# A four-block transformer kernel: tokens loaded first and the zero fill later, one token list less before the first expert, and a last expert that ends tile by tile

## The diff under test

At the beginning, the first tokens are loaded by ScalarE's queue ahead of its weights; the 12 MB of zero fill, and four small copies of the context's values (`cv`, so far issued by ScalarE at tile 3), move behind the other loads on SyncE's queue. ScalarE loads a function table by a dummy activation, splits the weights first and then scales the tokens; the context's products move behind the projection of tile 0, and the statistics of token groups 1, 2 and 3 go into the loop over tiles. In the selection, each of the four `v_l` cuts waits for the end of a round; the second expert's list moves behind the first rows, its matmuls behind the second slice of expert 0; the rows of expert 0 are waited for tile by tile; and the table of the Gelu is loaded by a dummy activation ahead of the first rows. The last expert runs its second layer tile by tile, each tile in a bank of its own, and each is finished and scattered alone.

```diff
@@ -484,7 +493,6 @@
             def load_tokens(g):
                 sp.dma_start(x[:, g * GT:(g + 1) * GT, :], x_tiled[:, g * GT:(g + 1) * GT, :]).then_inc(s[f"x_in{g}"], 16)
-            load_tokens(0)
             sp.dma_start(xc[:], ap["ctx"]).then_inc(s["consts"], 16)
             sp.dma_start(lnx_g[:], ap["lnx_g"]).then_inc(s["consts"], 16)
             sp.dma_start(lnx_b[:], ap["lnx_b"]).then_inc(s["consts"], 16)
@@ -495,15 +503,22 @@
             load_tokens(1)
             load_tokens(2)
             load_tokens(3)
+            sp.dma_start(wo[:], ap["wo0"]).then_inc(s["wo_in"], 16)
             sp.dma_start(bo[:], ap["bo0"].partition_broadcast(P)).then_inc(s["wo_in"], 16)
+            sp.dma_start(gate_w[:], ap["gate0"]).then_inc(s["gw_in"], 16)
+            sp.dma_start(gate1_w[:], ap["gate1"]).then_inc(s["gw_in"], 16)
+
+
+            sp.wait_ge(s["c_dve"], 8)
+            for bb in range(B):
+                for half in range(2):
+                    sp.dma_start(cv[half * C:(half + 1) * C, bb].bitcast(F32), v[bb * C:(bb + 1) * C, KT - 1].bitcast(F32)).then_inc(s["ctx_in"], 16)
             sp.wait_ge(s["zero_s"], 1)
             for part in (rows[0:ROUTED * P], results[0:ROUTED * P]):
                 sp.dma_start(part.rearrange("(n p) d -> p n d", p=P),
                              zeros[:].unsqueeze(1).broadcast_to((P, ROUTED, D))).then_inc(s["zeroed"], 16)
-            sp.dma_start(gate_w[:], ap["gate0"]).then_inc(s["gw_in"], 16)
-            sp.dma_start(gate1_w[:], ap["gate1"]).then_inc(s["gw_in"], 16)
             sp.wait_ge(s["qkv_s"], B * BT)
             sp.dma_start(w_raw[:, 0:FGU], ap["experts0"][0][:, 0:FGU]).then_inc(s["shared_in"], 16)
             attention_done(sp)
...
+            pool.wait_ge(s["c_pool"], 1)
+            pool.tensor_tensor(crs[:], crs[:], neg_half[:, 0:1], ALU.pow).then_inc(s["c_pool"], 1)
             low_tokens(0)
             low_tokens(1)
-            for g in range(2, GROUPS):
-                inverse_group(0, g, 1.0 + LN_EPS, LN_EPS * LN_EPS)
-            pool.wait_ge(s["c_dve"], 6)
-            pool.tensor_scalar(cms[:], cms[:], 1.0 / HD, RMS_EPS ** 2, ALU.mult, ALU.max).then_inc(s["c_pool"], 1)
-            pool.wait_ge(s["c_pool"], 3)
-            pool.tensor_tensor(cms[:], cms[:], neg_half[:, 0:H], ALU.pow).then_inc(s["c_pool"], 1)
+            inverse0(1)
             for b in range(B):
                 if b:
@@ -620,6 +632,13 @@
                     reciprocal_rms(n)
                     if j + 2 < BT:
                         low_tokens(n + 2)
+                    if n == 0:
+                        pool.wait_ge(s["c_dve"], 6)
+                        pool.tensor_scalar(cms[:], cms[:], 1.0 / HD, RMS_EPS ** 2, ALU.mult, ALU.max).then_inc(s["c_pool"], 1)
+                        pool.wait_ge(s["c_pool"], 3)
+                        pool.tensor_tensor(cms[:], cms[:], neg_half[:, 0:H], ALU.pow).then_inc(s["c_pool"], 1)
+                    if n in STATISTICS:
+                        inverse0(STATISTICS[n])
                     if n == 2:
                         pool.wait_ge(s["wsp_h"], 3)
                         pool.tensor_tensor(wo_l[:], wo[:], wo_h[:].bitcast(F32), ALU.subtract).then_inc(s["wsp_l"], 1)
...
@@ -753,19 +772,22 @@
             pool.dma_start(out_tiled, x[:]).then_inc(s["sadd"], 16)
+
             for c in range(CUTS):
                 cols = slice(c * CUT, (c + 1) * CUT)
                 pool.wait_ge(s["vs_hs"], c + 1)
+                pool.wait_ge(s["r1"], R1_GATES + PER_ROUND * (c + 1))
                 pool.tensor_tensor(v_l[0][:, cols], v_raw[:, cols], v_h[0][:, cols].bitcast(F32), ALU.subtract).then_inc(s["vs_ls"], 1)
             def gather(e):
                 pool.wait_ge(s["found_s"], 2 * (e + 1))
                 for t in range(CT):
+                    landed = s[f"got{t}"] if e == 0 else s[f"ga{e % 2}"]
                     pool.indirect_dma_start(
                         out=gathered[e % 2][:, t, :], out_offset=None, in_=rows1,
                         in_offset=bass.IndirectOffsetOnAxis(ap=tokens[:, e, t:t + 1], axis=0),
-                        bounds_check=T - 1, oob_is_err=False).then_inc(s[f"ga{e % 2}"], 16)
+                        bounds_check=T - 1, oob_is_err=False).then_inc(landed, 16)
             pool.wait_ge(s["row1"], (GROUPS + 1) * 16)
             gather(0)
@@ -776,8 +798,8 @@
                     pool.wait_ge(s["gval_s"], e + 1)
                     gather(e + 2)
                 pool.wait_ge(s["sadd"], 16 + e * (CT * 16))
-                pool.wait_ge(s["ys1"], 1 + (e + 1) * CT)
                 for t in range(CT):
+                    pool.wait_ge(s["ys1"], 1 + e * CT + t + 1)
                     pool.indirect_dma_start(
                         out=out, out_offset=bass.IndirectOffsetOnAxis(ap=tokens[:, e, t:t + 1], axis=0),
                         in_=ye1[:, t, :], in_offset=None, bounds_check=T - 1, oob_is_err=True,
...
@@ -789,9 +811,9 @@
             def copy(o, i, name, n=1):
                 act.activation(o, i, ACT.Copy).then_inc(s[name], n)
+            act.dma_start(x[:, 0:GT, :], x_tiled[:, 0:GT, :]).then_inc(s["x_in0"], 16)
             act.dma_start(wkvx[:], ap["wkvx"]).then_inc(s["ctx_in"], 16)
             act.dma_start(wqkv[:], ap["wqkv"]).then_inc(s["wq_in"], 16)
-            act.dma_start(wo[:], ap["wo0"]).then_inc(s["wo_in"], 16)
             def tokens_scaled(n):
...
@@ -832,20 +854,25 @@
                 cols = slice(n % BT * P, (n % BT + 1) * P)
                 act.activation(kT[:, :, 0, cols], heads(7), ACT.Identity, bias=zeros[:, 0:1], scale=k_gain[:]).then_inc(s["kh_s"], 1)
+            act.wait_ge(s["zero_s"], 1)
+            act.activation(shift[:, 0:1], zeros[:, 0:1], ACT.Identity, bias=zeros[:, 0:1], scale=zeros[:, 0:1])
+            act.wait_ge(s["ctx_in"], 16)
+            copy(wkvx_h[:], wkvx[:], "wsp_h")
+            act.wait_ge(s["wq_in"], 16)
+            copy(wqkv_h[:], wqkv[:], "wsp_h")
             act.wait_ge(s["consts"], 7 * 16)
             tokens_scaled(0)
-            act.wait_ge(s["ctx_in"], 16)
-            copy(wkvx_h[:], wkvx[:], "wsp_h")
             tokens_high(0)
-            act.wait_ge(s["wq_in"], 16)
-            copy(wqkv_h[:], wqkv[:], "wsp_h")
+            tokens_scaled(1)
+            tokens_high(1)
             act.wait_ge(s["c_dve"], 5)
             copy(ch[:], cf[:], "c_act")
-            tokens_scaled(1)
-            tokens_high(1)
-            act.wait_ge(s["c_pe"], 2)
...
@@ -860,6 +887,8 @@
                     values_high(n)
                     if j + 2 < BT:
                         tokens_high(n + 2)
+                    if n == 0:
+                        context_squares()
                     if n == 1:
                         act.wait_ge(s["wo_in"], 32)
                         copy(wo_h[:], wo[:], "wsp_h")
@@ -867,12 +896,6 @@
                         act.wait_ge(s["c_pe"], 3)
                         act.activation(kT[:, :, 0, CTX0:], heads(6), ACT.Identity, bias=zeros[:, 0:1],
                                        scale=k_gain[:]).then_inc(s["c_act"], 1)
-                    if n == 3:
-
-                        act.wait_ge(s["c_dve"], 8)
-                        for bb in range(B):
-                            for half in range(2):
-                                act.dma_start(cv[half * C:(half + 1) * C, bb].bitcast(F32), v[bb * C:(bb + 1) * C, KT - 1].bitcast(F32)).then_inc(s["ctx_in"], 16)
                     if j >= 2:
                         queries_high(n - 2)
                         keys_high(n - 2)
@@ -1200,6 +1223,7 @@
             for _ in weights_high(0, 0):
                 pass
             act.wait_ge(s["b_in"], 32)
+            act.activation(shift[:, 0:1], zeros[:, 0:1], ACT.Gelu, bias=zeros[:, 0:1])
             rows_high(0)
             with act.Fori(0, E // 2 - 1) as p:
                 for side in range(2):
...
             dve.tensor_scalar(xcn[:], xc[:], cmv[:, 0:1], crs[:], ALU.subtract, ALU.mult).then_inc(s["c_dve"], 1)
             dve.scalar_tensor_tensor(out=k_gain[:], in0=qk_col[:, 0:1], scalar=HD ** -0.5, in1=qk_col[:, 1:2],
                                      op0=ALU.mult, op1=ALU.mult).then_inc(s["gain_s"], 1)
-            dve.wait_ge(s["x_in1"], 16)
-            statistics(0, 1, x)
+            dve.wait_ge(s["wsp_h"], 2)
+            dve.tensor_tensor(wqkv_l[:], wqkv[:], wqkv_h[:].bitcast(F32), ALU.subtract).then_inc(s["wqk_l"], 1)
             dve.wait_ge(s["c_pe"], 1)
             for k in range(KX):
                 dve.tensor_scalar(cf[:, k, :], psum[0:PX, 6, k * P:(k + 1) * P], lnx_g[:, k:k + 1], lnx_b[:, k:k + 1],
                                   ALU.mult, ALU.add).then_inc(s["c_dve"], 1)
-            dve.wait_ge(s["wsp_h"], 1)
-            dve.tensor_tensor(wkvx_l[:], wkvx[:], wkvx_h[:].bitcast(F32), ALU.subtract).then_inc(s["mask_s"], 1)
-            dve.wait_ge(s["wsp_h"], 2)
-            dve.tensor_tensor(wqkv_l[:], wqkv[:], wqkv_h[:].bitcast(F32), ALU.subtract).then_inc(s["wqk_l"], 1)
```

(112 more changed lines are left out.)

## The computation

```python
x = x + attention0(context, layernorm(x), mask)   # keys and values from 64 context rows and all tokens; 4 heads
x = x + mixture0(layernorm(x))                    # a shared FFN, and 2 of 8 experts for each token
x = x + attention1(layernorm(x), context)         # keys and values from the context alone
x = x + mixture1(layernorm(x))                    # each of 8 experts chooses its 512 best tokens:
    S = sigmoid(xt @ Wg).T
    G, I = top_k(S, 512)                          # per expert
    hid = gelu(xt[I] @ W1 + b1)
    out[I] += (hid @ W2 + b2) * G
```

## Baseline

| What | Value |
|---|---|
| Time, median of 3 runs | 1134.38 us (1131.78 to 1135.12) |
| Time of the profiled execution | 1138.09 us |
| Span in the trace | 1136.5 us |
| TensorE busy | 970.7 us (85% of the span) |
| VectorE / ScalarE / GpSimd busy | 739.1 / 558.1 / 428.5 us |
| 30 to 77 us: VectorE, GpSimd busy; granted clock | 33.47, 28.14 us; 0.82 |
| 77 to 200 us (attention): TensorE busy; granted clock | 120.74 us; 0.97 |
| 897 to 920 us: TensorE busy; granted clock | 5.86 us; 0.50 |
| Squares of tile 0 (ScalarE) begin | 30.02 us |
| First and last gather of expert 0 are issued from | 908.31, 912.26 us and on |
| Second layer's products of the last expert | 1105.49 to 1116.30 us |
| First of its four scatters is issued | 1119.87 us |

### Profiler output for the unedited kernel

The page is one execution under the profiler, slowest core; times in us unless marked ns, Lnnn a source line. Parts: engine busy times, 40 slices in busy tenths (PEclk is TensorE's granted clock), DMA queues, the critical chain, the costliest instruction groups (busy, mean ns, idle before and its releaser), DMA issues.

```text
span 1136.5 us, 19541 instructions
## 1 busy us (share of the span) xinstructions
PE 970.7 (85%) x6718; PEld 896.1 (79%) x6719; DVE 739.1 (65%) x1690; ACT 558.1 (49%) x1260; POOL 428.5 (38%) x437
## 2 busy tenths in 40 slices
PE   2769999779999799999999999995783169999993
PEld 1658999658899789999999999994662158898993
DVE  5578888387988756644434433346897758877770
ACT  2538778356777653324444444432793043444530
POOL 3640111260532401763303333317754027444632
PEclk9879999898999999999999999998797579999997
DMA  9800000010000040231323323113118014454421
GB/s 331 275 1 1 2 1 1 1 52 1 1 1 2 1 146 10 103 120 32 122 107 115 115 78 133 61 56 96 42 53 281 19 39 126 117 169 130 120 30 18
DMA packets 44823, 88.33 MB, mean 78 GB/s; under 512 B 7122, under 2 KB 37906, under 8 KB 42450
## 3 DMA queue, kind: packets, MB, share of 16 engines
q0 software_dynamic: 10896, 36.84, 11.5%
q1 hardware_dynamic: 27666, 43.38, 11.2%
q10 hardware_dynamic: 6192, 7.21, 1.9%
HBM read 56.68 MB, written 30.21 MB: 76 GB/s over the span
## 4 chain that ended last, share of the span: by engine, by line
PE 71%; DVE 12%; ACT 5%; POOL 5%; issue 3%; DMA 2%; ACTq 0%; DVEq 0%; POOLq 0%; SPq 0%
PE psum L1970 40%; PE psum L2235 9%; PE psum L2486 7%; PE psum L2094 4%; PE psum L2221 3%; POOL rms L601 2%; DVE reached L1849 2%; PE psum L2075 1%; DVE dup L1253 1%; DVE hot L1900 1%; DMA xb<-expert_rows 1%; PE psum L2112 1%; ACT p L1115 1%; DVE pT_l L1382 1%; DVE neg_main L1374 1%
## 5 line engine op out<-in xcount | busy, mean ns | idle before, releaser
L1613 DVE TENSOR_TENSOR hT_l<-psum,hT_h 128x384 fp32r<-128x384 f32 x108 | 53.1, 491 | 122.8 <-ACT hT_h L790 122.1
L633 POOL TENSOR_TENSOR oT_l<-oT,oT_h 128x256 fp32r<-128x256 f32 x32 | 23.4, 731 | 213.0 <-ACT oT_h L790 213.0
L1970 PE MATMUL psum<-w_h,xbT_h 128*128 128x320 f32 (+1 forms) x304 | 101.1, 333 | 1.0 <-issue 0.9
L1970 PE MATMUL psum<-w_l,xbT_h 128*128 128x320 f32 (+1 forms) x304 | 98.2, 323 | 0.0
L1970 PE MATMUL psum<-w_h,xbT_l 128*128 128x320 f32 (+1 forms) x304 | 98.1, 323 | 0.0
L2235 PE MATMUL psum<-w_h,hT_h 128*128 128x256 f32 x324 | 94.1, 290 | 1.6 <-DVE hT_l L1613 1.6
L2235 PE MATMUL psum<-w_l,hT_h 128*128 128x256 f32 x324 | 91.8, 283 | 0.0
L781 POOL DMA_INDIRECT y<-ye,tokens x32 | 57.5, 1798 | 87.0 <-DVE ye L1959 79.7
L1382 DVE TENSOR_TENSOR pT_l<-psum,pT_h 128x512 fp32r<-128x512 f32 x128 | 84.3, 679 | 5.9 <-ACT pT_h L790 5.8
L665 POOL TENSOR_TENSOR w_l<-w_raw,w_h 128x4352 fp32r<-128x4352 f32 x8 | 77.3, 9661 | 24.7 <-ACT w_h L790 24.6
L790 ACT ACTIVATE pT_h<-psum 128x512 fp32r<-128x512 f32 x128 | 69.7, 602 | 27.5 <-PE psum L2094 27.3
(11 more groups left out here) (410 smaller groups left out, 3202.1 us busy)
## 6 DMA issues: line engine op xcount, KB each, us to landing
w_raw<-in_experts POOLq DMA_DIRECT2D x8, 2176.0 KB, 8.9
v_raw<-in_experts SPq DMA_DIRECT2D x8, 2048.0 KB, 8.4
expert_rows<-zeros SPq DMA_DIRECT2D x1, 6144.0 KB, 22.7
expert_results<-zeros SPq DMA_DIRECT2D x1, 6144.0 KB, 40.5
xb<-expert_rows SPq DMA_DIRECT2D x39, 128.0 KB, 2.0
expert_results<-y_sb ACTq DMA_DIRECT2D x38, 128.0 KB, 1.7
x<-in_x SPq DMA_DIRECT2D x4, 512.0 KB, 8.2
token_rows<-xn SPq DMA_DIRECT2D x4, 512.0 KB, 3.3
```

The lines of the kernel that those rows point to most:

```text
L1613: dve.tensor_tensor(hT_l[:, 3 * c:3 * c + whole, :], psum[:, 5 + c, 0:whole * P].rearrange("p (k c) -> p k c", k=whole), hT_h[:, 3 * c:3 * ...
L1970: last = pe.matmul(o, l, r, start=n == 0, stop=n == len(pairs) - 1)
```

## Expected

Serial chains bound three stretches, TensorE the untouched bulk between. Beginning 11, selection 7.5 and end 7.2 us sum to 25.7 us, taking 1134.4 to 1109 us; range 1102 to 1118 us.

## Timing with the edit

New time over old: 0.9767, so faster.

The changed kernel took 1107.67 us (median of 4, 1105.65 to 1109.93) against 1133.95 us: ratio 0.9767, 95% interval 0.9747 to 0.9787, 26.3 us less. It lies in the forecast range, 1.3 us from the forecast of 1109 us.

What follows compares the result with a forecast made beforehand.

Steps and rivals of the forecast that it cites:

- Beginning, start to attention: Start to attention: earlier first projection and ScalarE no longer held back, less time given back in the loop; net 11 us.
- Weight cuts paced to the rounds: Selection: GpSimd's `v_l` cuts slowed `cand` and `base`; started with a round's count, a cut ends within it; 3.5 us.
- Rows of the first expert, tile by tile, second list later: Before expert 0: first gather about 1.3 us shorter, three transposes hidden by taking tiles as they land; 3.5 us.
- Gelu table, less the list's products inside an expert: Selection and expert 0: the table's 1.28 us goes, the list's matmuls inside expert 0 cost 0.6 us.
- Last expert tile by tile: End: only one tile remains behind the last product, fourth scatter issued at 1118.2 instead of 1125.45 us; net 7.2 us.
- a first projection at about 15 us: Beginning: tokens first on their queue, weights split at once, context's products behind tile 0; projection 11.5 us earlier than 26.52.
- ScalarE's free queue: Beginning: copies of context values held ScalarE back 3.94 us; on SyncE's queue they cost nothing.
- the statistics moved into the loop: Loop over tiles: statistics, normalization and context sums load nearly full VectorE and GpSimd; 4.5 us given back.
- Slower by a low clock: First attention: clock stays at 0.75 to 0.82, 123 us become 159, kernel 1145 us; chance of slower 0.02.

## Looking back

### Why the prediction was right, and which terms were off

**Main cause.** The kernel lost time in three serial stretches and the change shortened all three; the TensorE-bound bulk between them gave nothing back that can be seen: the gains of the stages add up to the 26.3 us of the whole. The largest is the beginning: attention starts at 65 us instead of 75. Applied alone, the beginning gave 1124.5 us, the selection 1125.6 us and the end 1126.9 us, each against 1135.7 us in runs beside them.

| Term, us less | Forecast | Measured |
|---|---|---|
| Beginning, start to attention | 11 | 9.8 (means of three profiled runs each: 76.6, 74.2, 73.1 and 63.9, 65.3, 65.2 us, the last with the copies back on ScalarE ahead of the zero fill) |
| Weight cuts paced to the rounds | 3.5 | 3.8 |
| Rows of the first expert, tile by tile, second list later | 3.5 | 3.3 |
| Gelu table, less the list's products inside an expert | 0.7 | 1.8 to 2 (the whole stage of the experts) |
| Last expert tile by tile | 7.2 | 7.0 |
| Sum | 25.7 (the selection's terms add up to 7.7, and 7.5 went into the sum) | 25.7 to 25.9; the times gave 26.3 |

**Beginning.** It was forecast that a first projection at about 15 us would save 11.5 us, ScalarE's free queue 3.9 us, and that the statistics moved into the loop would give back 4.5 us. Measured: the projection began at 16.33 us, 10.2 us earlier; the constants, not the tokens, arrived last (10.58 us). The kernel before was the latest of three traces with the old beginning; over three traces of each kind, the squares of tile 0 came 9.2 us earlier (29.35 to 20.11 us). What remained came close to the forecast. From those squares to attention it took 43.9 to 46.6 us with the old beginning, 41.0 with only the loads moved, and 43.8 to 45.2 us with the whole of it: some 4 us gained with the loads and copies and 3 to 4 given back in the loop. How the two share it rests on the single trace with the loads alone, and part of it may be the clock (1.00 from 40 to 60 us in that trace, 0.81 and 0.84 in two with the whole beginning). With only the transfers moved, the kernel took 1129.7 us (5 to 6 us less), so by subtraction about half of the beginning's gain is the order of the engines' programs, which was not run alone: weights split while the tokens are on the way, and the context's products behind tile 0 instead of ahead of it.

**The copies: right size, reason incomplete.** The forecast took the 3.94 us that ScalarE stood still as the price of issuing four copies there. It was the price of issuing them against 12 MB of zero fill: with copies back on ScalarE and the zero fill early, attention started at 68.2 us, ScalarE stood 4.01 us, and the kernel took 1114.8 us; with copies on ScalarE and the zero fill behind them, ScalarE stood 1.37 us, attention started at 65.2 us, and the kernel took 1108.0 us, no slower than the change. So the later zero fill alone removes the cost. Whether moving the copies to SyncE alone would, with the zero fill still early, was not tried; the change makes both moves.

**Selection.** That GpSimd's cuts stretched two one-element operations to 1.81 and 2.26 us, and would not if each began with a count, held: both took 0.16 us and the count kept its 2.35 us, which is 3.8 us less for the eight rounds. The Trainium skill, "SBUF — State Buffer", section "Who interferes with whom", says that a VectorE instruction with two SBUF inputs contends with a GpSimd instruction that reads SBUF, and it calls the pair of ports that they share an exclusive lock. The trace agrees: `cand` and `base` read two operands from SBUF and took about 2 us beside cuts of 2.3 us; the count, which reads PSUM, took 2.35 us beside a cut and without one. That the rows of the first expert would be ready 3.5 us sooner held too, with 3.3 us: the first gather took 1.13 us on GpSimd instead of 2.34 us, when the second list's 2.2 us comparison on VectorE no longer ran beside it, and three of the four tiles were transposed before the last one landed (4.58 us from its gather to the first product instead of 6.67).

**The step that failed: the Gelu table.** It was priced at one load of 1.28 us beside expert 0, less 0.6 us for the second list's products; the stage of the experts became 1.8 to 2 us shorter. First, that load was nearly hidden: TensorE had 12 products to do in that time, the first seven at a low clock (0.43 us apart, where the later ones are 0.23), and waited 0.43 us. Against this stand 0.40 us for the list's products, so expert 0, from its first product to that of the next expert, took 27.36 us before, 27.12 us in the changed kernel and 27.33 us with the selection's part alone. Second, there were three loads, not one, one in each pass of the loop over pairs of experts. The fifth expert, at full clock and with such a load, took 24.34 to 24.38 us in the four traces that have the load and 23.29 to 23.33 in the five without it: 1.05 us less. On the chain, TensorE waited for the first Gelu there, and with the table loaded ahead it does not; of the selection's other parts none touches that expert. The third became shorter by 0.8 us in the changed kernel (26.23 to 25.42), but the traces spread: 26.08 to 26.23 with the load, 25.34 to 25.97 without. The second, which had no load, took 25.75 to 26.24 us in the traces with the old selection and 25.76 to 26.14 us in those with the new one, no clear change. No run leaves out the early table alone. The Trainium skill, "ScalarE activation tables: per-element evaluation and per-set limits", section "Table sets in the compiler and the runtime", says that the back end places table loads per block; the three loads in a loop body agree with it. With the dummy call ahead of the loop the body had none.

**End.** It was forecast that with only one tile to finish behind the last product the last scatter would come 7.2 us sooner; the stage became 7.0 us shorter. A scatter costs 1.86 us from issue to issue, and three of them (5.6 us) now run beside products instead of behind them; from the last product to the first scatter behind it, it took 1.6 us instead of 2.9, as one tile has to be finished and not four. The forecast took 1116.30 us for the end of the last product, but that was the end of the 90th of 96; the last ended at 1117.00 us. The 0.7 us were in part made up by the finishing, forecast at 1.9 us. The layer took 11.5 us in either order.

**Slower by a low clock.** The forecast named a first attention at the clock of the stretch before it as the way to a slower kernel. It didn't come: the 123 us from attention's start had 0.95, where they had 0.97.

### What to carry to other kernels

Add up a change's gains stretch by stretch, each from the row that ends last there, and ask in each whether the bulk behind it can give them back; here nothing was seen of that, and the terms added up to within 1 us. Count an overhead over the whole trace before pricing it: a function's table inside a loop is loaded in each pass, and one dummy call ahead of the loop removes all of them. When an engine stands still while it issues small transfers, look at what large transfer is running before moving the issue.

### What the runs showed of the hardware

- A copy of 128 KB took 0.6 us to issue with nothing else in flight. While 12 MB of zeros were being written on another engine's queue, the first of four still took 0.54 us, the other three 1.3 to 1.6 us each (1.33, then 3.19 for two); the engine that issued them stood still for it. On the queue of the zero fill itself, the small load behind it took 17.34 us to issue in the kernel before.
- Runs of one and the same beginning started attention at 73.1, 74.2 and 76.6 us. The granted clock of 40 to 60 us went with it: 0.91, 0.83 and 0.75. That of the longer stretch from 30 to 77 us did not: 0.84, 0.76 and 0.82. So three traces don't show that the clock made the difference. The kernel before, end alone, and loads alone, 40 to 60 us (length, then busy time of PE, PEld, DVE, ACT, POOL, then clock, DMA share, GB/s):

```profile
40.00:60.00 20.00, 16.59 (x85) 14.83 (x84) 12.17 (x18) 10.50 (x23) 11.55 (x12) 0.75 0.54 171
```

```profile
40.00:60.00 20.00, 15.80 (x92) 13.83 (x91) 14.89 (x22) 11.61 (x26) 13.00 (x14) 0.91 0.55 170
```

```profile
40.00:60.00 20.00, 14.94 (x100) 12.97 (x98) 17.57 (x25) 12.67 (x28) 13.83 (x16) 1.00 1.05 347
```

In a loop where TensorE waits in turns for small operations, its clock is thus not a given, and single traces of such a stretch differ by 3.5 us with nothing changed.
